# Collecting a second tile of chunk 0 on TensorE, and moving the pair work of later chunks

## The diff under test

Tile 1 of chunk 0 now gets the treatment of tile 0: its three gathers are counted by themselves, PE collects and turns it ahead of the first second-layer group, its pairs are weighed behind group 4 of tile 0, and only tiles 2 and 3 go through the scratch; their pairs are formed and weighed inside tile 1. The pairs of chunk 1 move from tiles 1 and 2 of chunk 0 into tiles 2 and 3, and in all later chunks the pairs of the next chunk move from tiles 0 and 1 into tiles 1 and 2. Gathers of the next chunks and the number of warm-up matmuls change too.

```diff
-GATHERS_FIRST = [([], range(0, 6)), ([], range(6, GPC)), ([], []), ([0], [1, 2, 3])]
+GATHERS_FIRST = [([], []), ([], [0, 1, 2]), ([], range(3, GPC)), ([0], [1, 2, 3])]
+SET1_AHEAD = 7
...
-WARM = 12
-WARM_AGAIN = 3
+WARM = 18
+WARM_AGAIN = 2
 HEAD = -(-TB // GS)
+NEXT = HEAD
+REST = GPC0 - HEAD - NEXT
...
+EARLY_TILES = 2
+EARLY = EARLY_TILES * TILE
...
-PAIRS_AT = {(0, 3): 0, (0, 5): 1, (0, 8): 2, (1, 1): 3, (1, 5): 4, (1, 7): 5, (1, 9): 6}
-WEIGH_AT = {(0, 7): 0, (0, 9): 1, (1, 2): 2, (1, 5): 3, (1, 9): 4, (2, 2): 5, (2, 5): 6}
-KEEP_SPREAD_AT = 0, 0
-
-PAIRS_FIRST = {(1, 8): 0, (1, 9): 1, (2, 1): 2, (2, 3): 3, (2, 5): 4, (2, 7): 5, (2, 8): 6}
-WEIGH_FIRST = {(2, 0): 0, (2, 2): 1, (2, 4): 2, (2, 6): 3, (2, 7): 4, (2, 8): 5, (2, 9): 6}
-KEEP_SPREAD_FIRST = 1, 2
+PAIRS_AT = {(1, 1): 0, (1, 3): 1, (1, 5): 2, (1, 8): 3, (2, 1): 4, (2, 3): 5, (2, 5): 6}
+WEIGH_AT = {(1, 3): 0, (1, 5): 1, (1, 7): 2, (2, 1): 3, (2, 3): 4, (2, 6): 5, (2, 8): 6}
+KEEP_SPREAD_AT = 1, 0
+
+PAIRS_FIRST = {(2, 8): 0, (2, 9): 1, (3, 1): 2, (3, 3): 3, (3, 5): 4, (3, 7): 5, (3, 8): 6}
+WEIGH_FIRST = {(3, 1): 0, (3, 2): 1, (3, 4): 2, (3, 5): 3, (3, 7): 4, (3, 8): 5, (3, 9): 6}
+KEEP_SPREAD_FIRST = 2, 3
...
-REST_AT = {(0, 9): [0, 1, 2, 3, 4, 5, 6]}
+REST_AT = {(1, 1): [0, 1], (1, 3): [2, 3], (1, 5): [4], (1, 7): [5, 6]}
 TURN_REST_AT = (0, 9)
-WEIGH_REST_AT = {(0, 9): [0, 1, 2, 3, 4, 5, 6]}
+WEIGH_REST_AT = {(1, 5): [0, 1], (1, 7): [2, 3], (1, 9): [4, 5, 6]}
+WEIGH_NEXT_AT = (0, 4)
+NEXT_HIGH_AT = 2
+NEXT_LOW_AT = (0, 7)
...
                     if first and k == 0:
-                        pool.wait_ge(scratch_in, 16 * GS)
+                        for i in range(SET1_AHEAD, GPC):
+                            gather(i, rows_b, emb_b, emb_b_in)
...
                         if (k, g) in pairs_at and not last:
                             form_pairs(c + 1, pairs_at[k, g])
-                        if (k, g) == (TPC - 1, 3) and not last:
+                        if (k, g) == (TPC - 1, 9 if first else 3) and not last:
                             x1_low(c + 1, 0)
...
+                        if first and (k, g) == WEIGH_NEXT_AT:
+                            weigh_early(1, next_pairs, EARLY).then_inc(next_x1_done, 1)
...
+            pe.wait_ge(next_in, 16 * NEXT)
+            pe.wait_ge(head_xt_ready, 1)
+            collect([(2, range(2, 3), 0), (0, range(3, 6), 1), (1, range(3, 6), 4), (2, range(3, 4), 7)], next_done)
             pe.wait_ge(w0_ready, 1)
...
+            weigh_early(0, head_pairs, 0).then_inc(head_x1_done, 1)
+            pe.wait_ge(next_ready, 1)
+            nc.tensor.matmul(MISC[0:ZMAX, 0:TILE], same, follow, start=True, stop=True).then_inc(next_spread_done, 1)
+            turn_early(follow, Y[4], SPREAD, next_turned)
+            pe.wait_ge(next_spread_ready, 1)
+            nc.tensor.transpose(XT[:, 1, :], follow, ident[0:F, 0:F]).then_inc(next_xt_done, 1)
```

More of the change, by code:

```diff
@@ L56 @@
 NG = len(GROUPS)
-WARM = 12
-WARM_AGAIN = 3
+WARM = 18
+WARM_AGAIN = 2
 HEAD = -(-TB // GS)
+NEXT = HEAD
+REST = GPC0 - HEAD - NEXT
+SAMPLES = [0, GS * HEAD, GS * (HEAD + NEXT)]
+EARLY_TILES = 2
+EARLY = EARLY_TILES * TILE
 TURNS = SPT * SPT * (ZT - 1) + ZMAX
@@ L158, in tower_kernel @@
         turn, same = turns[:, 0:TURNS], turns[:, TURNS:TURNS + ZMAX]
-        head = sum2[0:F, 0:TILE]
+        head, follow = sum2[0:F, 0:TILE], sum2[0:F, TILE:2 * TILE]
         wt1 = rot[:, 0:4, :]
@@ L200, in tower_kernel @@
         head_in = sem("head_in")
+        next_in = sem("next_in")
         head_done = sem("head_done")
@@ L211, in tower_kernel @@
         head_xt_ready = sem("head_xt_ready")
+        next_done = sem("next_done")
+        next_ready = sem("next_ready")
+        next_spread_done = sem("next_spread_done")
+        next_spread_ready = sem("next_spread_ready")
+        next_xt_done = sem("next_xt_done")
+        next_xt_ready = sem("next_xt_ready")
+        next_turned = sem("next_turned")
+        next_pairs = sem("next_pairs")
+        next_x1_done = sem("next_x1_done")
+        next_x1h_ready = sem("next_x1h_ready")
+        next_x1l_ready = sem("next_x1l_ready")
+        rest_spread_kept = sem("rest_spread_kept")
         scratch_in = sem("scratch_in")
@@ L257, in tower_kernel @@
         STORES = GS + 2
+        FIRST_STORES = GS + 1
         def chunks(eng, body):
@@ L299, in store_rest @@
             def store_rest():
+                first = EARLY // D
                 for s in range(GS):
[L302 to L305, removed]
+                    n = min(REST, CB - SAMPLES[2] - s * REST)
+                    src = emb[s * FC:(s + 1) * FC, HEAD + NEXT:HEAD + NEXT + n, :]
+                    sp.dma_start(bass.AP(tensor=scratch_t, offset=(SAMPLES[2] + s * REST) * D,
+                                         ap=[[CHUNK, FC], [FC * CHUNK, 2], [1, n * D]]),
+                                 src.rearrange("f (o i) d -> f o (i d)", o=1).to_broadcast([FC, 2, n * D])
+                                 ).then_inc(scratch_in, 16)
+                n = SAMPLES[2] - first
+                src = emb[(GS - 1) * FC:GROWS, HEAD + NEXT - n:HEAD + NEXT, :]
+                sp.dma_start(bass.AP(tensor=scratch_t, offset=EARLY,
+                                     ap=[[CHUNK, FC], [FC * CHUNK, 2], [1, n * D]]),
+                             src.rearrange("f (o i) d -> f o (i d)", o=1).to_broadcast([FC, 2, n * D])
+                             ).then_inc(scratch_in, 16)
             def load_x0(c, before=None):
-                sp.wait_ge(scratch_in, c * (16 * STORES) + 16 * GS)
-                lo = TILE if before is None else 0
+                sp.wait_ge(scratch_in, c * (16 * STORES) + 16 * FIRST_STORES)
+                lo = EARLY if before is None else 0
                 if before is not None:
@@ L340, in _ @@
                 sp.dma_start(w1raw[:, cols], args["w1"][:, cols]).then_inc(w1_in[i], 16)
-            sp.wait_ge(emb_in, 16 * (GPC0 - HEAD))
+            sp.wait_ge(next_in, 16 * NEXT)
+            sp.wait_ge(emb_in, 16 * REST)
             store_rest()
@@ L348, in _ @@
             with sp.Fori(1, NCH - 1) as c:
-                sp.wait_ge(emb_in, c * (16 * GPC) + 16 * (GPC0 - HEAD))
+                sp.wait_ge(emb_in, c * (16 * GPC) + 16 * REST)
                 store_x0(emb, before=c)
@@ L371, in set_rows @@
                 if not first:
-                    pool.wait_ge(emb_in, c * (16 * GPC) - 16 * (2 * GPC - GPC0 + HEAD))
-                    pool.wait_ge(scratch_in, c * (16 * STORES) - 16 * (STORES - GS))
+                    pool.wait_ge(emb_in, c * (16 * GPC) - 16 * (2 * GPC - REST))
+                    pool.wait_ge(scratch_in, c * (16 * STORES) - 16 * (STORES - FIRST_STORES))
                 nc.gpsimd.tensor_copy(where[:, :], rows_all[:, bass.ds(c * GPC + (GPC0 - GPC), GPC)]
@@ L382, in gather_first @@
             def gather_first(i):
-                n = GROWS if i != HEAD - 1 else GROWS - FC
+                n = GROWS if i != GPC0 - 1 else GROWS - FC
                 nc.gpsimd.indirect_dma_start(
@@ L417, in body @@
                         pool.wait_ge(x2_ready, t)
+                    else:
+                        pool.wait_ge(head_xt_done, 1)
+                        pool.wait_ge(next_xt_done, 1)
                     nc.gpsimd.tensor_tensor(sum2[:, :], sum4[:, 0:2 * M], sum4[:, 2 * M:4 * M],
                                             ALU.add).then_inc(pool_step, 1)
-                    if first and k == 0:
-                        pool.wait_ge(head_done, 1)
                     pool.wait_ge(pool_step, t * POOL_STEPS + 4)
@@ L427, in body @@
                     if first and k == 0:
-                        pool.wait_ge(scratch_in, 16 * GS)
+                        for i in range(SET1_AHEAD, GPC):
+                            gather(i, rows_b, emb_b, emb_b_in)
+                    if first and k == 1:
+                        pool.wait_ge(scratch_in, 16 * FIRST_STORES)
+                        pool.wait_ge(next_done, 1)
                         set_rows(2, rows_now, first=True)
@@ L450, in _ @@
             pool.wait_ge(rows_set, 1)
-            for i in range(GPC):
+            for i in range(SET1_AHEAD):
                 gather(i, rows_b, emb_b, emb_b_in)
@@ L507, in body @@
                         x1_high(c, 1)
-                    if k == TPC - 1 and not last:
+                    if k == TPC - 1 and not last and not first:
                         act.wait_ge(y_done, t * NG)
@@ L517, in body @@
                         if a == 0:
-                            if first and k == 0:
-                                act.wait_ge(head_xt_ready, 1)
+                            if first and k < EARLY_TILES:
+                                act.wait_ge(head_xt_ready if k == 0 else next_xt_ready, 1)
                             else:
@@ L538, in body @@
                             keep_tail(c)
-                        if a < 2 and k == 1 and not first:
+                        if first and k == 0 and a == NEXT_HIGH_AT:
```

(124 more changed lines are left out.)

10 lines of the change are left out of this document (1 added, 9 removed).

## The computation

```python
def _L0_rec_ref(inputs, f0, f1, f2):
    x0 = inputs                       # (512, 39, 16)
    xk = inputs
    outs = []
    for W in [f0, f1, f2]:
        b, f, d = x0.shape
        g = xk.shape[1]
        z = jnp.einsum('bfd,bgd->bfgd', x0, xk).reshape(b, f * g, d)
        cur = jnp.einsum('bpd,pm->bmd', z, W)
        outs.append(cur)
        xk = cur
    result = jnp.concatenate(outs, axis=1)
    return jnp.sum(result, axis=-1)

e = jnp.stack([tbl_0[ids[:, 0]], ..., tbl_38[ids[:, 38]]], axis=1)
z = _L0_rec_ref(e, L0_rec_f0, L0_rec_f1, L0_rec_f2).reshape(512, -1)
h = jnp.concatenate([z, dense_ctx], axis=1)
h = jnp.maximum(h @ W_top1 + b_top1, 0.0)
h = jnp.maximum(h @ W_top2 + b_top2, 0.0)
y = h @ W_top3
```

## Baseline

| What | Value |
| --- | --- |
| Median time of the runs | 656.79 us |
| Profiled execution: its own time / its span | 660.85 us / 658.6 us |
| PE busy / PE on the chain that ended last | 97% / 84% |
| DVE / POOL / ACT busy | 80% / 73% / 65% |
| PE busy and granted clock, 20 to 40 us | 13.95 us, 0.88 |
| PE busy and granted clock, 40 to 60 us | 19.59 us, 0.87 |
| PE busy and granted clock, 80 to 260 us, each 20 us | 20.00 us, 1.00 |

### Its profile

One profiled execution on the slowest core, in us unless ns is written; L12 is line 12 of the kernel. 1 busy time (PEld: TensorE's weight loads), 2 busy tenths in 40 slices (PEclk: granted clock), 3 DMA queues, 4 the chain that ended last, 5 costly groups with the idle time before them and its releaser, 6 DMA issues.

```text
span 658.6 us, 13095 instructions
## 1 busy us (share of the span) xinstructions
PE 641.2 (97%) x2571; PEld 472.3 (72%) x2571; DVE 529.8 (80%) x1682; ACT 428.3 (65%) x1356; POOL 483.3 (73%) x502
## 2 busy tenths in 40 slices
PE   6789999999999999999999999999999999999998
PEld 6555777787777777777778777777777777875673
DVE  3857979888787979798988888788979898875782
ACT  2634677776666767666777666676666667785661
POOL 6776687978788888888797888878888864665000
PEclk8969999999999999999999999999999999998999
DMA  6462404040221304040404022130404040200000
GB/s 216 122 206 105 134 5 142 3 123 22 82 63 37 108 12 133 12 133 3 142 3 135 10 85 60 51 93 12 133 11 134 3 141 0 84 1 0 0 1 0
DMA packets 32588, 45.44 MB, mean 69 GB/s; under 512 B 7444, under 2 KB 15688, under 8 KB 32318
## 3 DMA queue, kind: packets, MB, share of 16 engines
q1 hardware_dynamic: 27422, 43.97, 20.5%
q0 software_dynamic: 5152, 1.32, 2.5%
HBM read 42.68 MB, written 2.58 MB: 69 GB/s over the span
## 4 chain that ended last, share of the span: by engine, by line
PE 84%; POOL 4%; issue 3%; DMA 3%; DVE 2%; ACT 2%; SPq 2%; DVEq 0%; ACTq 0%; POOLq 0%
PE Y L821 20%; PE Y L822 19%; PE Y L823 19%; PE X L767 13%; PE MISC L788 5%; POOL emb L384 2%; PE Y L891 1%; DMA rot<-x_scratch 1%; PE Y L938 1%; PE Y L919 1%; POOL emb L378 1%; SPq L319 1%; PE Y L921 1%; PE Y L920 1%; DVE pairs L628 1%
## 5 line engine op out<-in xcount | busy, mean ns | idle before, releaser
L668 DVE SCALAR_TENSOR_TENSOR accd<-Y,x0t,accd 128x128 f32<-128x128 f32 x1216 | 335.4, 345 | 54.2 <-PE Y L823 53.2
L528 ACT ACTIVATE prod<-Y,x0t 128x128 f32<-128x128 f32 x1024 | 290.6, 376 | 63.3 <-PE Y L823 60.7
L821 PE MATMUL Y<-w1h,x1h 128*128 128x512 f32 (+1 forms) x640 | 295.9, 462 | 2.7 <-DVE x1l L704 1.3
L822 PE MATMUL Y<-w1l,x1h 128*128 128x512 f32 (+1 forms) x640 | 248.4, 388 | 0.0
L823 PE MATMUL Y<-w1h,x1l 128*128 128x512 f32 (+1 forms) x640 | 247.1, 386 | 0.0
L378 POOL DMA_INDIRECT emb<-in_tables,rows_now x140 | 134.1, 958 | 34.4 <-issue 22.8
L821 PEld LDWEIGHTS Y<-w1h,x1h 128*128 128x128 f32 x640 | 120.9, 189 | 49.8 <-DVE accd L668 10.4
L822 PEld LDWEIGHTS Y<-w1l,x1h 128*128 128x128 f32 x640 | 121.2, 189 | 42.8 <-issue 18.3
L823 PEld LDWEIGHTS Y<-w1h,x1l 128*128 128x128 f32 x640 | 120.9, 189 | 24.2
L767 PE MATMUL X<-pairs,w 126*128 126x512 f32 (+1 forms) x224 | 114.6, 594 | 5.3 <-DVE pairs L628 5.0
L399 POOL TENSOR_TENSOR sum<-prod 128x512 f32<-128x512 f32 x64 | 82.8, 1294 | 29.9 <-ACT prod L528 29.0
(11 more groups left out here) (105 smaller groups left out, 328.7 us busy)
## 6 DMA issues: line engine op xcount, KB each, us to landing
rot<-x_scratch SPq DMA_DIRECT2D x105, 252.0 KB
spread<-x_scratch SPq DMA_DIRECT2D x15, 252.0 KB
w<-in_w SPq DMA_DIRECT2D x1, 2496.0 KB, 10.8
emb<-in_tables,rows_now POOLq DMA_INDIRECT x140
x_scratch<-emb SPq DMA_DIRECT2D x42, 50.0 KB
rot<-x_scratch SPq DMA_DIRECT2D x7, 189.0 KB
x0c<-x_scratch SPq DMA_DIRECT2D x15, 78.0 KB
G<-in_w SPq DMA_DIRECT2D x1, 1024.0 KB, 5.2
```

The costliest lines, as they stand in the source:

```text
L528: done = nc.scalar.activation(prod[:, par, a, i * M:(i + 1) * M], Y[(k * NG + g) % NY][:, i * M:(i + 1) * M], ACT.Copy, scale=x0t[:, k, f: ...
L668: nc.vector.scalar_tensor_tensor(out=acc, in0=src, scalar=x0t[:, k, f:f + 1], in1=other, op0=ALU.mult, op1=ALU.add).then_inc(acc_step, 1)
L821: nc.tensor.matmul(out_y, x1h[:, here], w1h[:, cols], start=True, stop=False)
L822: nc.tensor.matmul(out_y, x1h[:, here], w1l[:, cols], start=False, stop=False)
```

## A guess before measuring

PE (TensorE) was taken as the limit from chunk 1 on, so waits there are paid in full. From 656.8 us, minus 3 for the start, plus 14 for fourteen chunks, it predicted 668 us, range 654 to 674.

## Timing with the edit

New time over old: 1.0407, so slower.

The changed kernel takes 685.55 us (681.17 to 687.12) against 656.61 us (656.14 to 658.74) of the kernel before; these medians lie 28.9 us apart. The ratio on record, which is not the quotient of the two medians, is 1.0407, 95% interval 1.0364 to 1.0451, so 24 to 30 us slower. The forecast was 668 us, range 654 to 674. The profiled execution took 684.05 us, its span is 682.1 us.

The account below looks back on a forecast made before the run.

Parts of the forecast that it names:

- main cause: Chunks 1 to 14: PE waits for the pair of z=0, weighed behind group 3 of tile 1; 14 to 15.5 us lost.
- the start: Chunk 0: filling PE's 12.95 us hole between tiles 0 and 1 with tile 1 wins some 2 us, at best 4, once.
- the first pair: Tile 1, chunks 1 to 14: pair of z=0 ready at 226.96 us, PE done with group 3 at 225.94; wait 1.0 us.
- 14 chunks would cost 14 to 15.5 us: Chunks 1 to 14: a PE wait of 1.0 us, perhaps 1.1 us, in each chunk.
- similar small wait: Group 3 of tile 2 in chunks 1 to 14: would perhaps raise PE's wait per chunk from 1.0 to 1.1 us.
- 15.5 − 8.2 − 3.2 − 1.5 − 1: Chunk 0: hole and low clock, less added work, weighing of tiles 2 and 3, and two hand-overs; some 2 us won.
- hand-over: End of tile 3 of chunk 0, which takes over seven weighings from tile 2: about 1 us.
- the 8.2 us for the added work: Chunk 0: second set of turns 3.2 us, small weighings 3.3 us, collecting, spreading and transposing about 1.7 us.
- The strongest way to the other side: DVE less late, waits under 0.2 us a chunk, chunk 0 wins 6 us by unfallen clock: 653 us; chance of faster 0.19.
- the rows before: Earlier kernel's tile 1 timeline: DVE starts group 1 at 225.24 us, sums end 226.28, pair 226.96; PE's group 3 ends 225.94.

## Review

### Why the prediction was right in its main cause, and wrong in its size and about the start

The main cause is the steady loop. With the pair and weighing tables of the later chunks changed alone, the kernel took 679.24 us against 658.01 us, a ratio of 1.0336 or 22.1 us; with the whole change the ratio was 1.0407, or 26.7 us. PE is the limit there, and in each of 14 chunks it stands for a set of pairs that DVE has not finished.

**That PE would wait 1.0 us per chunk on the first pair: right.** The forecast took the end of ACT's product, DVE's four sums and the pair, 226.96 us, against PE's arrival at 225.94 us. The trace of the changed kernel records 1.02 us, in every steady chunk, ended by the pair. The record counts from the modelled end of the matmul ahead; the like of the forecast, the pair's landing at 122.40 us against PE being due at 121.36 us, is 1.04 us. With the weighings moved one or two groups further and the pairs left in place, the kernel took 664.06 us and a chunk lasted 35.59 us instead of 37.20, so the distance is the cause, and neither the new places nor the load of ACT or DVE.

A page of the Trainium skill, Perfetto Trace Analysis, section Optimization Strategy, takes a gap that repeats on the engine that should be saturated as a possible sign of too little SBUF or PSUM. Here such a gap went away with the same buffers when one table of places changed, so the measurement points to the schedule.

**That 14 chunks would cost 14 to 15.5 us: too small; they cost 22.** This is the term that was mis-sized. Two things were missing from it. First, a wait costs more than its record: the weighing started 1.18 us after it was due and took 0.10 us longer, and tile 1 lasted 11.14 instead of 9.84 us, 1.30 us more. The forecast put the pair's end and the weighing's start at one instant (they lie 0.14 us apart) and priced the wait at its idle time. Second, the "similar small wait" in tile 2 was held to be 0.1 us and is 0.30 us: tile 2 takes 11.04 us, and 10.74 us with the weighings later. No wait is recorded for it, since the modelled end of the matmul ahead of it overlaps the gap. Together 1.60 us, times 14 is 22.4 us. The total of 668 us was low by its own terms too: it took the low end of this range, and 3 us for the start where the sum for the start gives 1.6.

**That the start would win 2 us, at best 4: wrong in sign.** With the tables of the later chunks put back and only the start changed, the kernel took 662.09 us, 3.6 us (1.6 to 5.5) slower than before; the whole change with the weighings moved further, whose chunks last 35.59 us, lost 4.9 us (2.7 to 7.0). The step that failed is the end of the sum of chunk 0, "15.5 − 8.2 − 3.2 − 1.5 − 1": for tile 3, which takes over the seven weighings of tile 2, it held only about 1 us of hand-over. That hand-over came (tile 0 of chunk 1 takes 8.2 us in the changed kernel, later ones 7.2), but the time by which tiles 2 and 3 themselves grow was put at nothing, and it is 7.8 us: together they take 30.4 us instead of 22.6, which is more than the 6.5 us by which PE was ahead at the end of tile 1. The sum took the arrival of data for granted and the clock for full. (a) In tile 3 PE turns x0c, the embeddings of chunk 1, and that load was now late: the last three of its gathers stood behind POOL's sums of tile 0, so the loads of chunk 1 began at 47.27 us instead of 36.68, and PE waited 3.11 us for x0c and 1.23 us for a pair. (b) Behind that wait the granted clock was 0.50 from 60 to 64 us. (c) Ahead of tile 0 PE waited 3.80 us for the gathers of tile 1, a wait the sum did not hold either, and between 17 and 20 us every profiled kernel with the new start ran at 0.50; with the old one it was 0.84 in the kernel before and 1.00 in the kernel with only the loop's tables changed.

That the 8.2 us for the added work came near is luck. Its largest terms, 3.2 us of turns and 3.3 us of weighings, were read from 11.67 to 18 us of the kernel before, where the granted clock was 0.51 to 0.52. In the changed kernel the added work took PE 4.5 us (0.96 for collecting, 2.04 from the spread to the transpose, 1.48 for the weighings), and with the wait of 3.80 us that was left out it makes 8.3.

On (b), the Trainium skill's page TensorE: Matmul & The Clock Gate, section Loop structure matters more than you think, sets DMA waits between matmuls, which leave the array at its low clock, against loops in which other engines empty PSUM meanwhile. The trace agrees: 0.50 behind the 3.11 us wait for a DMA, 1.00 throughout the loop with its 1.02 us waits. The wait need not be for a DMA: with the loop tables changed alone, the clock was 0.50 from 28 to 34 us, behind a wait of 3.26 us for DVE's pairs.

Taking away one late load did not give the time back. With x0c loaded first, tile 3 lost its wait and its low clock, 16.8 instead of 22.4 us, yet the kernel took 684.30 us; a wait of 1.88 us on POOL's sums, new in chunk 1, took 2.0 us of the gain. With the start alone changed and all gathers of chunk 1 issued ahead, tiles 2 and 3 took 22.7 us, as before the change, which shows that late loads had made them grow; but the time was 663.55 us, as tile 0 of chunk 1, where the loads of chunk 2 were late, took 16.25 us instead of 8.95. Shown is that several waits stand one behind the other; how much of the 3.6 us goes to the low clock at 17 us and how much to the loads was not separated. A kernel with all gathers ahead and the weighings further from their pairs was not run, so whether this start can win at all stays open.

**The strongest way to the other side**, waits under 0.2 us and a start that wins 6 us, did not happen in either half: DVE was as late as the rows before had said, 1.04 us against 1.02, and the clock did fall.

### What to carry to other kernels

Where one engine is the limit, place a consumer behind its producer by the producer's whole chain, not by a count of steps: here product 1.14, sums 1.04 and pair 0.68 us, 2.86 us behind the first group of the tile, against the three groups of 0.69 us, 2.07 us, that PE has there up to the weighing. Placing the weighings one or two groups further was worth 21 us. Price a wait in such a loop by the time from one fixed instruction to the same of the next round, since the recorded idle time was 1.02 us per chunk where 1.60 us were lost. When a prologue is shortened, list what each later stage needs from memory and when it lands, or the next late load takes the gain.

### What the runs showed of the hardware

The low clock can last while PE is busy. Two profiled kernels whose programs are the same up to chunk 1, the changed kernel with the tables of the later chunks put back and the changed kernel itself, differ behind the wait for the gathers of tile 1: in the first the clock is 0.50 to 28 us with PE busy all the time, in the second it recovers by 24 us.

The tables of the later chunks put back (stretch, busy time and count of each engine, clock, DMA share, GB/s):

```profile
17.00:20.00 3.00, 2.93 (x17) 2.76 (x18) 1.07 (x2) 1.30 (x3) 2.27 (x4) 0.50 0.09 12
20.00:24.00 4.00, 4.00 (x19) 3.77 (x19) 0.61 (x3) 1.57 (x4) 3.08 (x4) 0.50 0.21 38
24.00:28.00 4.00, 4.00 (x16) 3.43 (x15) 3.48 (x7) 2.48 (x7) 3.08 (x3) 0.50 0.62 162
```

The changed kernel:

```profile
17.00:20.00 3.00, 3.00 (x17) 2.82 (x18) 1.17 (x2) 1.30 (x3) 2.21 (x4) 0.50 0.08 10
20.00:24.00 4.00, 4.00 (x28) 3.67 (x28) 1.70 (x5) 2.22 (x7) 3.09 (x4) 0.83 0.20 37
24.00:28.00 4.00, 4.00 (x22) 3.38 (x21) 4.00 (x9) 4.00 (x15) 2.58 (x3) 1.00 0.50 135
```

Tile 1 starts at 36.81 us in the first and at 32.44 us in the second: 4.4 us between two executions of the same program up to there, which is as much as the whole effect of the start. What made the one recover sooner is not shown.
